# Local attention in a three-block kernel: q scaled by its norm beside k on GpSimd, scores negated, a masked minimum as the exponential's bias

**Profile.** One profiled execution on the slowest core, in us unless ns is written; L12 is line 12 of the kernel. 1 busy time (PEld: TensorE's weight loads), 2 busy tenths in 40 slices (PEclk: granted clock), 3 DMA queues, 4 the chain that ended last, 5 costly groups with the idle time before them and its releaser, 6 DMA issues. The chain is left out here.

```text
span 4029.3 us, 53273 instructions
## 1 busy us (share of the span) xinstructions
PE 3799.2 (94%) x18464; PEld 2888.4 (72%) x18464; DVE 1837.4 (46%) x4210; ACT 1226.5 (30%) x2660; POOL 864.7 (21%) x750
## 2 busy tenths in 40 slices
PE   7999997999999996999999979999999879999998
PEld 5777775777767774777777757676777567777776
DVE  5565554555555553433333245455555443333332
ACT  2232322444444441111111134444444311111111
POOL 1111103333333334100000043233333260000000
PEclk9998987999999997999999989999999989999999
DMA  2101102000000003100000020000000031111111
GB/s 76 64 33 36 62 22 90 22 12 19 22 20 22 22 11 112 38 27 27 27 27 27 11 80 22 22 22 22 21 12 19 31 101 27 27 27 27 27 28 20
DMA packets 105970, 137.10 MB, mean 34 GB/s; under 512 B 21994, under 2 KB 50650, under 8 KB 105708
## 3 DMA queue, kind: packets, MB, share of 16 engines
q1 hardware_dynamic: 101100, 125.29, 9.4%
q0 software_dynamic: 4608, 8.39, 1.4%
HBM read 83.33 MB, written 50.33 MB: 33 GB/s over the span
## 5 line engine op out<-in xcount | busy, mean ns | idle before, releaser
L19 PE MATMUL up_mlp<-hT_hi_mlp,w_hi_mlp 128*128 128x512 f32 (+1 forms) x1408 | 562.1, 399 | 15.3 <-DVE hT_lo_mlp L1337 11.6
L20 PE MATMUL up_mlp<-hT_lo_mlp,w_hi_mlp 128*128 128x512 f32 (+1 forms) x1408 | 559.6, 397 | 0.0
L21 PE MATMUL up_mlp<-hT_hi_mlp,w_lo_mlp 128*128 128x512 f32 (+1 forms) x1408 | 559.3, 397 | 0.0
L1345 DVE SCALAR_TENSOR_TENSOR u_mlp<-up_mlp,b_col_mlp,gelu_mlp 128x512 f32<-128x512 f32 (+1 forms) x176 | 132.1, 751 | 882.7 <-ACT gelu_mlp L1288 882.7
L911 ACT ACTIVATE prob_att<-score_att,minus_top_att,rnorm_att 128x384 f32<-128x384 f32 (+2 forms) x512 | 319.6, 624 | 407.8 <-DVE minus_top_att L987 403.3
L858 PEld LDWEIGHTS o_bank_att<-v_att,probT_att 128*128 128x128 f32 x2304 | 297.9, 190 | 192.0 <-issue 172.6
L1288 ACT ACTIVATE gelu_mlp<-up_mlp,b_col_mlp 128x512 f32<-128x512 f32 (+1 forms) x176 | 120.9, 687 | 1023.8 <-PE up_mlp L21 1023.8
L984 DVE CUSTOM_DVE_ANT_0 score_att<-s_bank_att,mask_att 128x384 f32<-128x384 f32 (+2 forms) x512 | 231.7, 453 | 410.8 <-PE s_bank_att L838 374.7
L838 PE MATMUL s_bank_att<-kT_att,qT_att 64*128 64x384 f32 (+2 forms) x1024 | 376.9, 456 | 5.5 <-ACT kT_att L901 2.2
L858 PE MATMUL o_bank_att<-v_att,probT_att 128*128 128x64 f32 x2304 | 356.0, 282 | 0.1
L19 PE MATMUL gen_att<-w_hi_att,hT_hi_att 128*128 128x512 f32 x768 | 323.7, 421 | 32.0 <-ACT raw_att L896 11.3
(11 more groups left out here) (149 smaller groups left out, 6340.2 us busy)
## 6 DMA issues: line engine op xcount, KB each, us to landing
z_att<-z SPq DMA_DIRECT2D x16, 1024.0 KB, 5.6
y<-z_att SPq DMA_DIRECT2D x64, 256.0 KB, 2.0
y_mlp<-y SPq DMA_DIRECT2D x16, 1024.0 KB
w_raw_mlp<-in_L_ffn_w_dram SPq DMA_DIRECT2D x60, 256.0 KB, 3.5
x_cross<-in_x_dram SPq DMA_DIRECT2D x8, 1024.0 KB, 5.7
out_dram<-x_cross SPq DMA_DIRECT2D x32, 256.0 KB, 2.1
z<-z_cross SPq DMA_DIRECT2D x32, 256.0 KB, 2.0
z<-y_mlp SPq DMA_DIRECT2D x32, 256.0 KB, 2.2
```

The costliest lines, as they stand in the source:

```text
L19: pe.matmul(out, lhs_hi, rhs_hi, start=first, stop=False)
L20: pe.matmul(out, lhs_hi, rhs_lo, start=False, stop=False)
L21: return pe.matmul(out, lhs_lo, rhs_hi, start=False, stop=last)
L1345: dve.scalar_tensor_tensor(out=u[0:r, :], in0=bank[pair_of(p, place(c, last))][0:r, :], scalar=b1_col[0:r, 0, c:c + 1], in1=gelu[0:r, :], ...
```

**Old kernel.**

- measured time, median of 3 runs: 4025.1 us (4013.68 to 4033.96)
- span of the profiled execution: 4029.3 us
- PE busy: 3799.2 us (94%)
- DVE busy: 1837.4 us (46%)
- ACT busy: 1226.5 us (30%)
- POOL busy: 864.7 us (21%)
- first local attention, about 660 to 1600 us: PE 868.07 us busy of 940, PEclk 0.96
- second, about 2480 to 3300 us: PE 760.56 us busy of 820, PEclk 0.96

**Computes.**

```python
q = l2norm(q) * qs                      # per head, per token
k = l2norm(k) * ksc
q, k = rotary_xpos(q, k)                # q: cos * scale, sin * scale;  k: cos / scale, sin / scale
sim = jnp.einsum('bhwid,bhwjd->bhwij', bq * QK_SCALE, bk)
mask = (i < j) | (i > j + WINDOW) | (j == -1)
sim = jnp.where(mask, -jnp.finfo(sim.dtype).max, sim)
attn = jax.nn.softmax(sim, axis=-1)
out = jnp.einsum('bhwij,bhwjd->bhwid', attn, bv)
```

**Modification.** The tables of k are negated, so the scores come out negated. GpSimd scales q and k of a tile in one instruction of 16 heads by both norms, and both Tq and Tk wait for it. The mask is +1e30 instead of -1e30. VectorE takes the minimum in place of the maximum; ScalarE reads it as bias with a scale of -1, and the one-column VectorE instruction that made the bias from the maximum and q's norm is gone.

```diff
-    return np.stack([qk_scale * cos * decay, qk_scale * sin * decay, cos / decay, sin / decay]).astype(np.float32)
+    return np.stack([qk_scale * cos * decay, qk_scale * sin * decay, -cos / decay, -sin / decay]).astype(np.float32)
...
                 pool.wait_ge(turn_done, tile * 2 + 4)
-                k_rows = turned[:, j % 2, 1, :].rearrange("p (h d) -> p h d", d=DH)
-                pool.tensor_tensor(k_rows, k_rows, rnorm[:, j, HEADS:2 * HEADS].unsqueeze(2).to_broadcast([P, HEADS, DH]),
-                                   ALU.mult).then_inc(k_scaled, 1)
+                qk_rows = turned[:, j % 2, :, :].rearrange("p m (h d) -> p (m h) d", d=DH)
+                pool.tensor_tensor(qk_rows, qk_rows, rnorm[:, j, :].unsqueeze(2).to_broadcast([P, 2 * HEADS, DH]),
+                                   ALU.mult).then_inc(qk_scaled, 1)
...
                     m = "qk".index(kind[1])
-                    if m == 0:
-                        pe.wait_ge(turn_done, n * (2 * J) + (2 * j + 3))
-                    else:
-                        pe.wait_ge(k_scaled, n * J + (j + 1))
+                    pe.wait_ge(qk_scaled, n * J + (j + 1))
...
-                act.wait_ge(minus_top_done, n * ITEMS + (i + 1))
-                act.activation(prob[:, i % 4, 0:N], score[:, i % 2, 0:N], ACT.Exp, bias=minus_top[:, i % 4:i % 4 + 1],
-                               scale=rnorm[:, q, h:h + 1], accum_out=total[:, q % 2, h:h + 1]).then_inc(prob_done, 1)
+                act.wait_ge(low_done, n * ITEMS + (i + 3))
+                act.activation(prob[:, i % 4, 0:N], score[:, i % 2, 0:N], ACT.Exp, bias=low[:, i % 4:i % 4 + 1],
+                               scale=-1.0, accum_out=total[:, q % 2, h:h + 1]).then_inc(prob_done, 1)
...
-                dve.tensor_tensor_reduce(score[:, i % 2, 0:N], s_bank[i % 2][:, 0:N], mask[:, KEYS - N:KEYS], 1.0, -3e38,
-                                         ALU.add, ALU.max, top[:, i % 4:i % 4 + 1]).then_inc(top_done, 1)
-                dve.wait_ge(top_done, n * ITEMS + (i + 3))
-                dve.scalar_tensor_tensor(out=minus_top[:, i % 4:i % 4 + 1], in0=top[:, i % 4:i % 4 + 1], scalar=-1.0,
-                                         in1=rnorm[:, q, h:h + 1], op0=ALU.mult, op1=ALU.mult).then_inc(minus_top_done, 1)
+                dve.tensor_tensor_reduce(score[:, i % 2, 0:N], s_bank[i % 2][:, 0:N], mask[:, KEYS - N:KEYS], 1.0, 3e38,
+                                         ALU.add, ALU.min, low[:, i % 4:i % 4 + 1]).then_inc(low_done, 1)
```

More of the change, by code:

```diff
@@ L574, in local_attention_block @@
     WINDOW = 256
-    NEG = -1e30
+    BIG = 1e30
     ITEMS = J * HEADS
@@ L637, in local_attention_block @@
         score = sb("score", [P, 2, KEYS])
-        top, minus_top = sb("top", [P, 4]), sb("minus_top", [P, 4])
+        low = sb("low", [P, 4])
         prob, probT = sb("prob", [P, 4, KEYS]), sb("probT", [P, 2, KEYS])
@@ L649, in local_attention_block @@
         hT_hi_done, cos_done, sin_done = sem("hT_hi_done"), sem("cos_done"), sem("sin_done")
-        turn_done, clamp_done, rnorm_done, k_scaled = sem("turn_done"), sem("clamp_done"), sem("rnorm_done"), sem("k_scaled")
-        s_done, top_done, minus_top_done, prob_done = sem("s_done"), sem("top_done"), sem("minus_top_done"), sem("prob_done")
+        turn_done, clamp_done, rnorm_done, qk_scaled = sem("turn_done"), sem("clamp_done"), sem("rnorm_done"), sem("qk_scaled")
+        s_done, low_done, prob_done = sem("s_done"), sem("low_done"), sem("prob_done")
         t_done, probT_done = sem("t_done"), [sem("probT_done0"), sem("probT_done1")]
@@ L732, in _ @@
             own, far = mask[:, WINDOW:KEYS], mask[:, 0:P]
-            pool.affine_select(out=own, in_=own, compare_op=ALU.is_ge, fill=NEG, base=0, pattern=[[-1, P]],
+            pool.affine_select(out=own, in_=own, compare_op=ALU.is_ge, fill=BIG, base=0, pattern=[[-1, P]],
                                channel_multiplier=1).then_inc(mask_done, 1)
-            pool.affine_select(out=far, in_=far, compare_op=ALU.is_ge, fill=NEG, base=0, pattern=[[1, P]],
+            pool.affine_select(out=far, in_=far, compare_op=ALU.is_ge, fill=BIG, base=0, pattern=[[1, P]],
                                channel_multiplier=-1).then_inc(mask_done, 1)
@@ L834, in scores @@
                         wait_read(pe, n, f"Tk{q}")
-                pe.wait_ge(top_done, n * ITEMS + (i + 1))
+                pe.wait_ge(low_done, n * ITEMS + (i + 1))
                 rows = slice(DH * (h % 2), DH * (h % 2) + DH)
@@ L976, in sums_and_sines, with lows @@
                    .then_inc(sin_done, 1)
-            def tops(n, i):
-                q, h = i // HEADS, i % HEADS
+            def lows(n, i):
+                q = i // HEADS
                 N = keys_of[q]
@@ L1007, in step @@
                     if t < ITEMS:
-                        tops(n, t)
+                        lows(n, t)
                     if LAG_T <= t < ITEMS + LAG_T and (t - LAG_T) % 2 == 1:
@@ L1019, in step @@
                             consume(label, n, p, g)
-            dve.sem_inc(top_done, 2)
+            dve.sem_inc(low_done, 2)
             dve.sem_inc(o_done, 2)
```

**Outcome.** The kernel now needs 2.9% more time.

The changed kernel takes 4145.06 us (median of 4 runs, 4136.17 to 4154.79) against 4020.02 us before on the same chip: a ratio of 1.0294 with an interval of 1.0257 to 1.033, or about 125 us more. The forecast was 4103 us with a range up to 4125 us: the right side, and too small by about 42 us.

What follows compares the result with a forecast made beforehand. TensorE was taken to bound the local attentions. A delay of 5.0 us per sequence, 4.7 us after VectorE's gain, made 75 us over 16 passes, plus some 3 us for two prologues: 78 us, or 4103 us, range 4080 to 4125 us.

Steps and rivals of the forecast that it cites:

- TensorE sets the end: Local attentions: TensorE is the bound, busy for 868 of 940 us in the first; the change takes nothing from it.
- the shorter chain to the exponential: One-column VectorE instruction between masked maximum and exponential goes; ScalarE's 403.3 us wait mostly mirrors TensorE's pace: close to nothing.
- The transposes of tile 1: Step 0: Tq1 and Tk1 both stand behind the scaling's end, one after the other; Tk1 starts about 1.4 us later.
- The transpose of q in tile 2: Step 9: Tq2, before without a wait, must await its tile's scaling; TensorE stands for about 3.6 us.
- the assumed 2.1 us: GpSimd's scaling instruction doubles its columns, so 1.04 us becomes about 2.1 us.
- The sum: Tiles 1 and 2 add up to 5.0 us per sequence, 4.7 us after VectorE's gain; 78 us in all.
- 0.2 us off at each of two places: VectorE, rid of a small instruction per item, may bring sums and sines 0.2 us earlier at each place.
- The strongest way to the other side: Shorter score-to-exponential chain frees banks, gaps close some 6 us per sequence: about 4005 us; faster by over 0.5%: 0.03.

**Why the prediction was right in direction and too small.**

**The main cause.** The changed kernel is slower because TensorE, which bounds the local attentions, now stands still twice per sequence until GpSimd has scaled q and k together, and because its granted clock then falls from 1.00 to 0.50. In one sequence this took the time from 104.55 to 112.71 us; with the waits kept but filled by unused matmuls, so that the clock stayed at 1.00, it was 109.26 us. So 4.7 us are the longer standstills and 3.4 us the lower clock. Over both attentions, 117.8 us longer in all, TensorE's waits for GpSimd grew by 78.2 us (from 29.2 to 107.4 us); the other 40 us or so are left for the clock, whose mean fell from 0.99 and 0.98 to 0.95. The longer GpSimd instruction in itself costs next to nothing: with both pairs of transposes moved behind other work it was still there, and two sequences in which the clock stayed at 1.00 took 104.02 and 105.68 us, against 104.55 us before.

**TensorE sets the end, and the shorter chain to the exponential is worth nothing: right.** With that part of the change alone the kernel took 4019.62 us, a ratio of 0.9993 (0.9976 to 1.0009). ScalarE waited 205.9 us in place of 403.3 us for VectorE, and the time did not move.

**The transposes of tile 1 start 1.4 us later: right.** TensorE's wait there went from 1.14 to 2.58 us.

**The transpose of q in tile 2 stands for about 3.6 us: right, slightly high.** It waited 3.31 us. The GpSimd instruction took 1.90 us for twice the columns, not the assumed 2.1 us.

**The sum: 78 us, and the waits alone did grow by 78.2 us.** That they agree this closely is partly luck: the forecast took 0.2 us off at each of two places and wrote 4.7 us per sequence where that gives 4.6, and the longer standstills of the sequence shown are 4.75 us. The failed step is what the sum left out: every microsecond was priced as if TensorE went on at full speed after a standstill. The time went from 78 to 125 us there. The period of one sequence shows it: 104.55 us before (from the scaling at 1204.32 to that at 1308.87), 112.71 us after (1241.21 to 1353.92). Of these 8.2 us, 4.75 are the longer standstills (1.44 + 3.31 us) and 3.4 the slow stretches behind them. Over 16 sequences that is more than the 117.8 us measured, because some sequences had slow stretches before the change already. Their price could be read there, behind a wait of only 1.14 us for GpSimd, first in the timeline of PE, then in the stretch of 2 us with the clock:

```profile
2700.45 0.66 PE L814 MATMUL gen_att<-ident,turned_att 128*128 128x128 f32 x4 [1.14 <-POOL turned_att L769]
```

```profile
2702.00:2704.00 2.00, 2.00 (x6) 1.61 (x5) 0.20 (x3) 0.58 (x2) 0.00 (x0) 0.50 0.45 119
```

**Which half of the GpSimd change costs: mostly the moved wait.** With the short scaling of k kept and only q's transpose made to wait for it, the kernel took 4099.32 us, a ratio of 1.0174 to the kernel before; the whole change stands at 1.0294, and the doubled instruction adds the rest by lengthening each standstill from 1.71 to 2.58 us and from 2.44 to 3.31 us.

**The strongest way to the other side did not occur.** Nothing was gained when the chain from score to exponential became shorter: that part alone left the time where it was, at 4019.62 us.

**What to carry to other kernels.**

A sum that puts a new wait on the engine that bounds a kernel needs a second term: the slower clock after it, which here added more than half to the price of standing still. A multiplication that moves from a small instruction off the path to one that a waiting transpose needs is paid in full, however much time it saves on engines that had idle time anyway. When an instruction of another engine must come first, place work without that need (here the projection of the next tile) ahead of the wait; but look at the next wait that this brings forward.

**What the runs showed of the hardware that was not expected.**

- The length of a standstill does not by itself tell whether the clock falls. In the kernel with the short scaling and the moved wait, 1.71 us at step 0 left it at 1.00 in one sequence and took it to 0.50 in another; 2.44 us at step 9 took it to 0.53 in one and left it at 1.00 in another. Before the change it fell behind one wait of 1.14 us and not behind others. With both pairs of transposes moved, it fell behind a wait of only 0.72 us, in a stretch of short matmuls and transposes, and stayed at 0.50 for some 17 us, while 0.74 us in the same place of another sequence left it at 1.00. What decides it was not isolated.
- VectorE's sine halves took 1.34 and 1.48 us while GpSimd was at work on rows of its own, and 0.41 us at their shortest. The Trainium skill ("GPSIMD Engine Reference", Specifications) names contention between GpSimd and VectorE instructions with two SBUF inputs, which these are; the trace agrees, with factors of 3.3 and 3.6.
- GpSimd's multiply took 1.04 us for 512 columns and 1.90 us for 1024.
